# New slots for side tasks on three engines, two of them between the steps of a softmax unit

**Profile.** How to read it: one execution, slowest core, us unless ns; L and a number is a source line. 1 busy time by engine, 2 the same in 40 slices (tenths; PEclk the granted TensorE clock), 3 DMA queues, 4 the chain that set the end, 5 groups by cost and what they waited for, 6 DMA issues and landing times.

```text
span 236.9 us, 5721 instructions; the slowest of 8 cores (233.5 to 236.9 us)
## 1 busy us (share of the span) xinstructions
PE 205.9 (87%) x2187; PEld 155.6 (66%) x2187; DVE 190.2 (80%) x367; ACT 159.2 (67%) x287; POOL 102.6 (43%) x164
## 2 busy tenths in 40 slices
PE   6479698567979999979999999889999979999881
PEld 1334366266847777859677878678778756878650
DVE  1035496896689999999988999999788989988872
ACT  2237725468758889989574799966779986967400
POOL 0000050887931990688073436890863280340000
PEclk9999999995899999999999999999999999999998
DMA  4994048994469971120899431208994000003003
GB/s 78 207 300 72 24 125 254 189 216 54 166 211 223 217 131 24 47 90 4 225 228 229 122 44 47 89 4 232 222 217 133 3 0 1 3 3 90 3 0 89
DMA packets 24763, 27.33 MB, mean 115 GB/s; under 512 B 14048, under 2 KB 19552, under 8 KB 24736
## 3 DMA queue, kind: packets, MB, share of 16 engines
q1 hardware_dynamic: 24128, 26.51, 47.4%
q10 hardware_dynamic: 608, 0.46, 0.9%
HBM read 17.78 MB, written 9.18 MB: 114 GB/s over the span
## 4 chain that ended last, share of the span: by engine, by line
PE 40%; DVE 24%; ACT 9%; issue 8%; DMA 6%; SPq 2%; POOL 0%; DVEq 0%; ACTq 0%; POOLq 0%
PE t_ps L666 8%; PE s_ps L655 8%; PE o_ps L677 5%; DVE smax L1289 5%; DVE qk_blocks L1232 4%; DMA qk_op<-qk_rows 4%; PE s_ps L658 3%; DVE prob L1298 3%; PE a_ps L633 3%; PE a_ps L701 2%; DMA qk_rows<-qk_blocks 2%; ACT probT L901 2%; DVE att_r L1321 2%; PE a_ps L594 2%; PE a_ps L555 2%
## 5 line engine op out<-in xcount | busy, mean ns | idle before, releaser
L895 ACT ACTIVATE prob<-prob 128x512 f32<-128x512 f32 x64 | 40.4, 631 | 21.9 <-DVE prob L1298 21.5
L1289 DVE TENSOR_REDUCE smax<-s_ps 128x8 f32<-128x512 f32 x64 | 43.3, 676 | 7.2 <-PE s_ps L658 7.0
L901 ACT ACTIVATE probT<-t_ps 128x512 f32<-128x512 f32 x64 | 37.8, 590 | 12.7 <-PE t_ps L666 12.6
L1298 DVE TENSOR_TENSOR prob<-s_ps,smax 128x512 f32<-128x512 f32 x64 | 44.3, 692 | 2.2
L655 PE MATMUL s_ps<-c_ident,c_middle 128*128 128x128 f32 x256 | 42.1, 288 | 3.4 <-DMA qk_op<-qk_rows 1.8
L666 PE MATMUL t_ps<-c_ident,prob 128*128 128x128 f32 x256 | 39.8, 279 | 5.6 <-ACT probT L901 5.6
L655 PEld LDWEIGHTS s_ps<-c_ident,c_middle 128*128 128x128 f32 x256 | 28.6, 145 | 13.5 <-issue 7.0
L666 PEld LDWEIGHTS t_ps<-c_ident,prob 128*128 128x128 f32 x256 | 27.5, 144 | 7.5 <-ACT prob L895 5.4
L677 PE MATMUL o_ps<-probT,v_op 128*32 128x128 f32 x512 | 27.5, 287 | 0.3 <-ACT probT L901 0.3
L658 PE MATMUL s_ps<-qk_op 96*128 96x128 bf16 x256 | 25.3, 221 | 0.0
L658 PEld LDWEIGHTS s_ps<-qk_op 96*128 96x128 bf16 x256 | 20.2, 99 | 0.8
(11 more groups left out here) (152 smaller groups left out, 412.1 us busy)
## 6 DMA issues: line engine op xcount, KB each, us to landing
qk_op<-qk_rows SPq DMA_DIRECT2D x24, 256.0 KB, 9.0
qk_rows<-qk_blocks SPq DMA_DIRECT2D x9, 512.0 KB, 3.5
qk_op<-qk_rows SPq DMA_DIRECT2D x6, 512.0 KB, 8.2
out<-out_sb SPq DMA_DIRECT2D x8, 256.0 KB, 7.3
xin<-x SPq DMA_DIRECT2D x6, 256.0 KB, 9.7
qk_op<-qk_rows SPq DMA_DIRECT2D x8, 192.0 KB, 6.9
qk_rows<-qk_blocks SPq DMA_DIRECT2D x3, 384.0 KB, 5.5
c_last<-in_last SPq DMA_DIRECT2D x1, 913.0 KB, 14.9
```

Of the source, the lines that this page charges most:

```text
L895: a(prob[:, u % RING, :], prob[:, u % RING, :], ACT.Exp).then_inc(sm["prob_ready"], 1)
L901: a(probT[:, u % 2, :], t_ps[:, :], ACT.Copy).then_inc(sm["probT_ready"], 1)
L1289: st.did(v_.tensor_reduce(smax[:, u % 2, :], seg, AX.X, ALU.max))
L1298: v_.tensor_tensor(prob[:, u % RING, :].rearrange("p (a j) -> p a j", j=TOK), seg, smax[:, b, :].unsqueeze(2).to_broadcast([P, 2 * R, TOK] ...
```

**Timings so far.**

- time, median of 3: 240.7 us (239.15 to 241.22)
- the profiled execution's own time: 238.7 us
- span of its slowest core: 236.9 us (cores 233.5 to 236.9)
- TensorE matmul, weight load: 205.9 us (87%), 155.6 us (66%)
- VectorE: 190.2 us (80%)
- ScalarE: 159.2 us (67%)
- GpSimd: 102.6 us (43%)
- chain that ended last, by engine: PE 40%, DVE 24%, ACT 9%, issue 8%, DMA 6%

**Reference program.**

```python
def local_mixer(x1):                       # 8x8 windows, 4 heads of 4 channels
    q, k, v = heads(x1_windows @ w_qkv.T + b_qkv)
    attn = softmax(q * hc**-0.5 @ k.T + pos_emb, axis=-1)
    return windows_back(attn @ v)

def global_mixer(x2):                      # 64x64 planes
    fre = rfft2(x2); amp, pha = abs(fre), angle(fre)
    amp, pha = amp * amp_w + amp_b, pha * pha_w + pha_b
    return abs(irfft2(amp * cos(pha) + 1e-8 + 1j * (amp * sin(pha) + 1e-8) + 1e-8))

def mixer(x):
    cat = concatenate([local_mixer(x[..., :16]), global_mixer(x[..., 16:])], -1)
    return cat @ proj_w.T + proj_b

x = x + conv3x3(sign(group_norm(x)), sign(w))    # one channel per group
x = x + mixer(group_norm(x))
```

**Modification.** VectorE's loop gets a place `mid` between the maximum of a unit (`find_max`) and its subtraction (`less_max`); TensorE's gets one between the scores and the turning of probabilities (`scores`, `turn_probs`). Slots and places of nearly all side tasks on TensorE, ScalarE and VectorE are changed; the tasks themselves, and GpSimd's and the DMA queue's lists, are the same.

```diff
@@ TensorE
...
 def turn(prev, cur, nxt, nx2):
-    first, side, last = {}, {}, {}
+    first, mid, side, last = {}, {}, {}, {}
...
-    run(side, at(1, 0, 0), prev, lambda: inverse_ky(prev))
-    run(side, 0, cur, lambda: values(cur, 1))
-    run(last, at(0, 0, 3), nxt, lambda: transpose_z(nxt))
-    run(first, at(4, 5, 8), nx2, lambda: transpose_in(nx2))
-    run(side, at(5, 5, 6), nxt, lambda: dft_rows(nxt))
+    run(side, at(6, 0, 1), prev, lambda: inverse_ky(prev))
+    run(last, 1, cur, lambda: values(cur, 1))
+    run(last, at(1, 0, 0), nxt, lambda: transpose_z(nxt))
+    run(first, at(4, 5, 7), nx2, lambda: transpose_in(nx2))
+    run(side, at(5, 5, 4), nxt, lambda: dft_rows(nxt))
...
     if cur is None:
-        run(side, at(0, 5, 4), prev, lambda: output_rest(prev))
-        run(side, at(4, 14, 5), prev, lambda: warm(10))
-        run(side, at(13, 15, 10), prev, lambda: output_att(prev, 0))
-        run(first, at(8, 14, 14), prev, lambda: output_att(prev, 1))
+        run(side, at(4, 6, 5), prev, lambda: output_rest(prev))
+        run(mid, at(5, 13, 8), prev, lambda: warm(10))
+        run(side, at(11, 9, 9), prev, lambda: output_att(prev, 0))
+        run(side, at(12, 8, 11), prev, lambda: output_att(prev, 1))
     else:
-        run(first, at(6, 6, 8), prev, lambda: output_rest(prev))
-        run(side, at(9, 7, 8), prev, lambda: output_att(prev, 0))
-        run(side, at(7, 7, 8), prev, lambda: output_att(prev, 1))
-    run(last, at(6, 7, 14), nx2, lambda: conv(nx2, 0))
-    run(last, at(6, 9, 6), nx2, lambda: conv(nx2, 1))
-    run(last, at(8, 8, 12), nxt, lambda: dft_cols(nxt, 0))
-    run(last, at(8, 8, 6), nxt, lambda: dft_cols(nxt, 1))
-    run(last, at(9, 10, 9), nx2, lambda: mean_of_means(nx2))
+        run(mid, at(7, 6, 8), prev, lambda: output_rest(prev))
+        run(side, at(6, 7, 8), prev, lambda: output_att(prev, 0))
+        run(side, at(9, 7, 8), prev, lambda: output_att(prev, 1))
+    run(last, at(6, 7, 12), nx2, lambda: conv(nx2, 0))
+    run(side, at(8, 9, 3), nx2, lambda: conv(nx2, 1))
+    run(last, at(8, 8, 13), nxt, lambda: dft_cols(nxt, 0))
+    run(last, at(8, 8, 3), nxt, lambda: dft_cols(nxt, 1))
+    run(last, at(9, 10, 10), nx2, lambda: mean_of_means(nx2))
...
-    run(side, 11, nx2, lambda: mean_of_squares(nx2))
+    run(last, at(10, 11, 14), nx2, lambda: mean_of_squares(nx2))
...
-    run(first, at(12, 15, 15), nxt, lambda: values(nxt, 0))
-    run(last, at(15, 15, 13), nx2, lambda: project_qk(nx2))
+    run(side, 15, nxt, lambda: values(nxt, 0))
+    run(side, 15, nx2, lambda: project_qk(nx2))
     for u in range(CH):
         for step in first.get(u, []):
             step()
         for i, v in ahead(u + 1, cur, nxt):
             scores(i, v)
+        for step in mid.get(u, []):
+            step()
         for i, v in behind(u - TURN_LAG, prev, cur):
             turn_probs(i, v)
         for step in side.get(u, []):
@@ ScalarE
 def turn(prev, cur, nxt, nx2):
...
-    run(first, at(1, 0, 0), nxt, lambda: take_qk(nxt + 1))
-    run(first, at(1, 0, 2), nxt, lambda: first_part(nxt + 1))
-    run(last, 0, prev, lambda: take_x2(prev))
+    run(first, at(1, 0, 2), nxt, lambda: take_qk(nxt + 1))
+    run(first, at(1, 0, 0), nxt, lambda: first_part(nxt + 1))
+    run(last, at(0, 0, 1), prev, lambda: take_x2(prev))
...
-    run(first, at(2, 4, 8), nxt, lambda: take_z(nxt))
+    run(first, at(2, 4, 7), nxt, lambda: take_z(nxt))
...
-    run(first, at(6, 5, 8), nxt, lambda: take_u(nxt))
-    run(first, at(6, 6, 10), nx2, lambda: sign(nx2))
+    run(first, at(6, 5, 12), nxt, lambda: take_u(nxt))
+    run(first, at(6, 5, 10), nx2, lambda: sign(nx2))
...
-    run(first, at(9, 9, 8), nxt, lambda: take_cosines(nxt))
-    run(side, at(11, 14, 15), nxt, lambda: amplitude(nxt))
+    run(first, 9, nxt, lambda: take_cosines(nxt))
+    run(side, at(12, 14, 15), nxt, lambda: amplitude(nxt))
...
     for u in range(CH):
         for step in first.get(u, []):
@@ VectorE
...
 def turn(prev, cur, nxt, nx2):
-    first, side, last = {}, {}, {}
+    first, mid, side, last = {}, {}, {}, {}
...
-    run(side, 0, cur, lambda: invert(cur, 0))
+    run(last, 0, cur, lambda: invert(cur, 0))
...
-    run(side, 0, prev, lambda: add_sums(prev, 0))
-    run(first, at(3, 1, 1), prev, lambda: invert_sums(prev, 0, 0))
-    run(first, 1, prev, lambda: invert_sums(prev, 0, 1))
-    run(last, at(4, 1, 2), prev, lambda: divide(prev, 0))
+    run(mid, 0, prev, lambda: add_sums(prev, 0))
+    run(first, at(5, 1, 1), prev, lambda: invert_sums(prev, 0, 0))
+    run(mid, at(3, 1, 1), prev, lambda: invert_sums(prev, 0, 1))
+    run(side, at(6, 1, 2), prev, lambda: divide(prev, 0))
...
-    run(side, at(4, 5, 6), prev, lambda: invert_sums(prev, 1, 0))
+    run(side, at(4, 5, 7), prev, lambda: invert_sums(prev, 1, 0))
...
-    run(first, at(2, 2, 1), nxt, lambda: blocks(nxt + 1, 0))
-    run(side, at(5, 6, 5), nxt, lambda: blocks(nxt + 1, 1))
-    run(side, at(5, 6, 6), nxt, lambda: blocks(nxt + 1, 2))
-    run(last, 5, nx2, lambda: negative_mean(nx2))
-    run(last, at(6, 6, 3), nx2, lambda: edges(nx2))
-    run(first, at(12, 8, 10), prev, lambda: finish(prev, 0))
-    run(first, at(15, 9, 12), prev, lambda: finish(prev, 1))
-    run(side, at(8, 8, 5), nx2, lambda: residual(nx2, 0))
+    run(first, at(2, 2, 0), nxt, lambda: blocks(nxt + 1, 0))
+    run(side, at(2, 6, 5), nxt, lambda: blocks(nxt + 1, 1))
+    run(side, at(5, 6, 11), nxt, lambda: blocks(nxt + 1, 2))
+    run(side, at(5, 5, 2), nx2, lambda: negative_mean(nx2))
+    run(last, at(6, 6, 0), nx2, lambda: edges(nx2))
+    run(first, at(10, 8, 10), prev, lambda: finish(prev, 0))
+    run(first, at(13, 9, 12), prev, lambda: finish(prev, 1))
+    run(side, at(8, 8, 0), nx2, lambda: residual(nx2, 0))
...
-    run(last, at(9, 10, 15), nx2, lambda: gather_stats(nx2))
+    run(side, at(9, 10, 13), nx2, lambda: gather_stats(nx2))
...
-    run(side, at(10, 11, 8), nx2, lambda: deviation(nx2))
-    run(first, at(12, 12, 3), nxt, lambda: half_turns(nxt))
-    run(side, at(11, 12, 8), nx2, lambda: variance(nx2))
+    run(last, at(10, 11, 4), nx2, lambda: deviation(nx2))
+    run(mid, at(13, 12, 5), nxt, lambda: half_turns(nxt))
+    run(mid, at(11, 12, 10), nx2, lambda: variance(nx2))
...
-    run(side, at(12, 14, 11), nx2, lambda: normalise(nx2))
+    run(side, at(12, 14, 12), nx2, lambda: normalise(nx2))
...
     for u in range(CH):
         for step in first.get(u, []):
             step()
         found = [find_max(i, v) for i, v in behind(u, prev, cur)]
+        for step in mid.get(u, []):
+            step()
         for i, v in behind(u, prev, cur):
             less_max(i, v, found[0])
```

**Estimate beforehand.** TensorE and VectorE were taken to share the limit from 61 to 219 us, with only idle time to win: 240.7 us less about 2.1 us of TensorE's idle time gives 238.6 us, range 234.8 to 242.0 us.

**After the run.** The kernel after takes 236.22 us (median of 4 runs, 234.48 to 237.94) beside 239.93 us before (4 runs, 238.17 to 241.22). The profiled execution took 234.48 us with a span of 232.7 us.

What follows compares the result with a forecast made beforehand.

Steps and rivals of the forecast that it cites:

- The sum: Four turns from 61 us: a quarter to a third of TensorE's 7.8 us idle time goes, about 2.1 us.
- The ramp up to 57 us is untouched: Start of the kernel, up to 57 us: the change was said to leave it as it was, no gain counted.
- The step that a task between the dependent maximum and subtraction gives back 0.1 us: VectorE, four turns: a dependent pair costs about 0.1 us more; four tasks a turn give back at most 1.6 us.
- The step that TensorE's holes can be filled: TensorE, four turns: side work moved next to waits, 5.2 us of them for turned probabilities, can fill some.
- The rival: Three turns: tasks ahead of subtractions delay exponentials, 3.6 us lost, 244.3 us; chance of slower by over 1% 0.17.
- Nothing counted for the tail: From 219 us: sums, reciprocal, division and store keep their order, so no gain was counted.

**Why the sum came near and its place was wrong.**

The kernel became 1.3% faster, about 3.2 us, and the main cause is the order of side tasks in the first image's turn. The old kernel with the new slots in that turn alone is 1.03% (0.67 to 1.38%) faster, about 2.5 of the 3.2 us; the new kernel with the old slots in that turn is 0.28% (-0.01 to 0.57%) faster than the old one. Two moves carry most of it: with the second part of the next image's q and k blocks made three slots earlier, in time that VectorE had spent waiting for scores, and the second half of the third image's convolution two slots later, no longer ahead of the scores of unit 8, the old kernel is 1.01% (0.65 to 1.36%) faster, 2.4 us. That the forecast of 2.1 us came near was luck: it took the gain out of idle time spread over four turns from 61 us on, and the three later turns, with most of that idle time, gave about 0.6 us.

- **The sum: no work is removed, only idle time can be won, a quarter to a third of TensorE's 7.8 us.** The first half holds: busy times are the same. The term was mis-sized, 2.1 us foretold and about 3.2 us measured, and above all misplaced. The 7.8 us were spread over four turns; the later three, with 6.2 us of that idle time, gave back 0.05, 0.11 and 0.44 us of length.
- **"The ramp up to 57 us is untouched", and a sum from 61 us on.** This step failed. The first image's units begin at 42 to 45 us, and the first turn gave most of its gain up to unit 8, to about 71 us in the old trace. One of the two moves puts 2.2 us of block products at about 53 us, which shortens VectorE's later wait for unit 5's scores, and leaves 1.3 us of them instead of 3.6 us behind unit 5, where the mean of the third image had to wait for VectorE. Between a core before and a core after whose TensorE was granted the same clock there (0.50), unit 5's wait falls from 3.20 to 1.51 us, and the stretch from its maximum to that mean from 4.86 to 3.20 us. With the other move, unit 8's maximum no longer waits 1.22 us for its scores. The busy table from 61 us on could not show this.
- **The step that a task between the dependent maximum and subtraction gives back 0.1 us, at most 1.6 us in all.** The trace agrees with the step on a small scale: a task that does not need the maximum starts 0.60 us after the maximum's start, where the subtraction started 0.71 us after it. The second and third turns became shorter by 0.05 and 0.11 us, about one pair each, so the bound was far above the worth; it also counted 16 such tasks, and the new kernel has 11 (2, 4, 3 and 2 in the four turns). The Trainium skill, "VectorE: DVE Perf Modes", The DRAIN you can't avoid, says that a next operation that is not held starts earlier than the flush of the one before would let it. The trace agrees: the task that needs no maximum starts 0.08 us before the recorded end of the maximum (0.68 us), the subtraction, which waits for it, 0.03 us behind that end.
- **The step that TensorE's holes can be filled by moving the output work next to them.** This happened without paying. Its waits for turned probabilities in the second turn fell from 1.1 to 0.4 us, and the turn kept its length: it carries 1.0 us more of matmuls instead. Putting the first turn's slots alone in place moved that same microsecond of work into the old second turn, at the same 47.43 us. In the first half of that turn, up to the maximum of unit 7, VectorE's one wait that shows is 0.23 us: unit 1 comes 0.9 us earlier with the new slots, unit 2 only 0.08 us. A wait filled on one engine is no gain while the other sets the pace.
- **The rival, that a task ahead of a subtraction starves the exponential.** (Its price, 244.3 us, lay outside the stated range, which ended at 242.0.) It did not come: ScalarE's waits for subtractions fell from 18.1 us (61 to 219 us, before) to 16.4 us (60 to 215 us, after). The reverse was seen. With the tasks of the mid places put ahead of the maximum, and on TensorE behind the turning, the new kernel takes about 1.7% (4 us) more: the variance then waits 1.03 us for TensorE's mean of squares, and a wait of 1.89 us for turned probabilities stands open. So with the new slots the mid places are needed; but the later turns of the old kernel, which has none, are only 0.7 us longer, so they are not where the gain over the old kernel comes from.
- **Nothing counted for the tail.** Held: 19.84 us from the last maximum to the end before, 19.76 us after.

How the gain of the two moves divides between them hangs on TensorE's clock. Alone, the blocks' move gave 0.30% (0.03 to 0.56%) and the convolution's 0.34% (0.11 to 0.57%). From unit 5's maximum to the next image the old order takes 30.1 us on cores granted 0.50 in that stretch (16 to 20 us behind the first maximum of the turn) and 29.6 us on cores granted 0.87 to 0.89. The blocks' move alone takes 1.1 to 1.4 us off the first and nothing off the second, the convolution's 0.8 to 1.0 us off the first and 0.8 off the second. What stays open: these are single executions, their cores' clocks were not set, and the time of either move alone is known to about 0.6 us either way. Some 0.6 us in the second half of that turn belong to further moves that were not run one by one.

**What to carry to other kernels.**

In a software pipeline, cut the trace at the same event of every image and compare the turns one by one: where two engines share the pace, reordering filled a microsecond of waits and shortened the turn by less than a tenth of it, while the start-up turn, with its longer waits, gave 2.5 us for a handful of moves. Look there for an engine that idles and then does independent work just ahead of something another engine needs: do that work inside the wait. When two single traces are compared, first look at the granted clock in the stretch, and compare cores of a like clock. And do not put a long task, all in one piece, ahead of the next unit's input.

**What the runs showed of the hardware.**

The first turn of one and the same kernel differs between cores: 44.9 to 45.0 us on cores 0 to 2 and 46.2 to 47.0 us on the others in the kernel before, while the later turns agree to 0.04 us. From 56 to 60 us the busy table (span, busy times, then the granted clock as the third number from the end) reads on core 5

```profile
56.00:60.00 4.00, 4.00 (x27) 3.29 (x26) 1.38 (x2) 3.96 (x6) 2.46 (x5) 0.50 0.30 63
```

and on core 0

```profile
56.00:60.00 4.00, 3.54 (x39) 2.69 (x32) 2.03 (x4) 3.68 (x7) 3.32 (x6) 0.90 0.58 197
```

On core 5 TensorE ran at 0.50 for the whole stretch, its lower level of 1.2 GHz, on core 0 at the upper one, 2.4 GHz, for most of it. Ahead of this TensorE had idled on both, busy 2.22 and 2.55 of the 4 us from 52 to 56; on core 0 more of the time at the lower level fell into those 4 us (granted 0.68, on core 5 0.80). The same eight transposes of the third image took on core 5

```profile
57.77 1.97 PE L512 MATMUL a_ps<-c_ident,xin 128*128 128x128 f32 x8
```

and on core 0

```profile
56.33 1.32 PE L512 MATMUL a_ps<-c_ident,xin 128*128 128x128 f32 x8
```

so 1.97 against 1.32 us. This is a good part of the 1.2 to 2.1 us between the cores, and of unit 5's wait, 3.20 us on core 5 and 1.93 us on core 0. The Trainium skill, "TensorE: Matmul & The Clock Gate", What's actually happening, has the two levels and a clock that depends on how busy the array has been of late; the rows agree as far as they go. No run changed this alone. The old order of the first turn was also profiled in the kernel with only the later turns changed, where it took 44.14 and 44.15 us on the two cores granted 0.88 and 0.89 from 16 to 20 us behind its first maximum. With the new order and 0.89 it took 42.78 us, so with the clock up the order is worth about 1.4 us of the first turn. On cores granted 0.50 there, with 16.7 to 17.0 us up to unit 5's maximum, the old order took 46.77 to 47.01 us and the new one 44.35 to 44.46, about 2.5 us.
